# A two-layer decoder on one core: norms turned whole, native router products, work moved from GpSimd to ScalarE and TensorE

## The edit

- Norms one, two and five write the turned x once, in float32 (`xt_whole`); the third keeps halves; the fourth isn't turned.
- Routers multiply float32 tiles of tokens (stationary) by the gate (moving), with logits by tokens at once.
- ScalarE makes the expert pattern, the first four casts of the last experts' weights, the bf16 copy of x, and the high half of the third norm's weights; GpSimd's low half of these waits for the normed tiles.
- TensorE sums the masks in PSUM.
- x comes back from the first experts in four transfers; their block does not wait for them, and the statistics of the third norm wait for each.

```diff
-    def normalise(self, dve):
+    def normalise(self, dve, arrivals=None):
         for i in range(TILES):
+            if arrivals is not None and i % TPB == 0:
+                dve.wait_ge(arrivals[i // TPB], 16)
             dve.bn_stats(st[:, i, :], k.x[:, i, :]).then_inc(stats, 1)
...
-    def turn(self, pe):
+    def turn(self, pe, split=True):
             if i >= 4:
-                pe.wait_ge(low_out, i - 3)
+                pe.wait_ge(self.low_out if split else self.high_out, i - 3)
...
-    def split_high(self, act):
+    def copy_out(self, act, split=True):
+        to = k.xt[0] if split else k.xt_whole
...
 class Router:
     def multiply(self, pe, norm):
-        pe.wait_ge(self.weights.gate_split, 2)
-        for half in range(2):
-            pe.wait_ge(norm.low_out, TILES // 2 * (half + 1))
+        pe.wait_ge(self.weights.gate_in, 16)
+        for t in range(TILES):
+            pe.wait_ge(norm.high_out, t + 1)
             for c in range(KC):
-                last = split_matmul(pe, k.ps[0:self.experts, 4 + half, :], [g[:, c, :] for g in gate_s], ...)
-        for t in range(TILES):
-            pe.wait_ge(self.out, t // 4 + 1)
-            last = pe.transpose(k.ps[:, 6, t * self.experts:(t + 1) * self.experts], ...)
+                last = pe.matmul(k.ps[:, 6, t * self.experts:(t + 1) * self.experts],
+                                 k.xt_whole[:, c, t * P:(t + 1) * P], gate_w[:, c, :], start=c == 0, stop=c == KC - 1,
+                                 skip_group_check=True)
...
 def layernorm(nc, k, name, ...):
         def _(dve):
-            norm.normalise(dve)
+            norm.normalise(dve, arrivals)
+            if split:
                 norm.split_low(dve)
...
 def cross0(nc, k, io, weights):
-                    pe.wait_ge(whole, b + 1)
-                        last = pe.matmul(k.ps[0:DC, b, 0:S], k.kv[:, b * TPB + c, :], p32[:, c, b * S:(b + 1) * S],
+                        last = pe.matmul(k.ps[0:DC, b, 0:S], k.kv[:, b * TPB + c, :], k.xt_whole[:, c, b * S:(b + 1) * S],
-                    dve.tensor_tensor(p32[:, :, tok], k.xt[0][:, :, tok].bitcast(F32), k.xt[1][:, :, tok].bitcast(F32),
-                                      ALU.add).then_inc(whole, 1)
...
 def experts0(nc, k, io, tables):
-                sp.dma_start(k.x[:], tables.total[0:TOKENS, :].rearrange("(t p) c -> p t c", p=P)).then_inc(x_back, 16)
-                sp.wait_ge(x_back, 16)
+                for b in range(B):
+                    sp.dma_start(k.x[:, TPB * b:TPB * (b + 1), :],
+                                 tables.total[S * b:S * (b + 1), :].rearrange("(t p) c -> p t c", p=P)).then_inc(k.x_back[b], 16)
...
 def attention1(nc, k, io):
+            def convert(act):
+                act.wait_ge(w_in, 16 * 7)
+                act.activation(w[0][:], w32[:], ACT.Copy).then_inc(w_split, 1)
             def prepare(pool, norm):
-                pool.wait_ge(w_in, 16 * 7)
-                pool.tensor_tensor(w[0][:], w32[:], k.one[:].rearrange("p (a c) -> p a c", a=1)
-                                   .broadcast_to([P, KC, NW + VB]), ALU.mult).then_inc(w_split, 1)
                 pool.wait_ge(w_split, 1)
+                pool.wait_ge(norm.normed, TILES)
                 pool.tensor_tensor(w[1][:], w32[:], w[0][:].bitcast(F32), ALU.subtract).then_inc(w_split, 1)
-            layernorm(nc, k, "ln3", fetch, prepare)
+            layernorm(nc, k, "ln3", fetch, prepare, convert, arrivals=k.x_back)
...
 def cross1(nc, k, io, weights):
-        def prepare(pool):
-            weights.clear_spread(pool)
-            pool.wait_ge(mask_cast, 2)
-            for b in range(B):
-                pool.tensor_tensor(masked[:, TPB * b:TPB * (b + 1), :], query_32[:],
-                                   key_32[:, b:b + 1, :].broadcast_to([P, TPB, S]), ALU.add).then_inc(mask_set, 1)
         def convert(act):
+            act.activation(identb[:], k.ident[:], ACT.Copy).then_inc(mask_cast, 1)
             act.wait_ge(mask_in, 32)
-            act.activation(query_32[:], query_mask[:], ACT.Copy).then_inc(mask_cast, 1)
-            act.activation(key_32[:], key_mask[:], ACT.Copy).then_inc(mask_cast, 1)
-        layernorm(nc, k, "ln4", fetch, prepare, convert)
+            act.activation(query_far[:], query_mask[:], ACT.Copy, scale=MASKED).then_inc(mask_cast, 1)
+            act.activation(key_far[:], key_mask[:], ACT.Copy, scale=MASKED).then_inc(mask_cast, 1)
+        layernorm(nc, k, "ln4", fetch, weights.prepare, convert, split=False, turned=False)
-                weights.prepare(pool)
+            def _(pe):
+                pe.wait_ge(mask_cast, 3)
+                for b in range(B):
+                    for t in range(TPB * b, TPB * (b + 1)):
+                        pe.matmul(far(t), identb[:], query_far[:, t % TPB, :], start=True, stop=False, skip_group_check=True)
+                        last = pe.matmul(far(t), identb[:], key_far[:, b, :], start=False, stop=True, skip_group_check=True)
+                    last.then_inc(mask_set, 1)
             def _(act):
                     act.activation(scores[:, t, :], scores[:, t, :], ACT.Exp, bias=nmax[:, t:t + 1]).then_inc(exped, 1)
+                weights.spread_out(act)
             def _(dve):
-                dve.wait_ge(mask_set, B)
                     link(dve.tensor_tensor(scores[:, tiles, :], scores[:, tiles, :], k.xn[:, tiles, :], ALU.mult))
-                    link(dve.scalar_tensor_tensor(out=scores[:, tiles, :], in0=masked[:, tiles, :], scalar=MASKED,
-                                                  in1=scores[:, tiles, :], op0=ALU.mult, op1=ALU.add))
+                    dve.wait_ge(mask_set, b + 1)
+                    link(dve.tensor_tensor(scores[:, tiles, :], scores[:, tiles, :],
+                                           k.ps[:, b, :].rearrange("p (t s) -> p t s", t=TPB), ALU.add))
...
 class Experts1Weights:
-    def clear_spread(self, pool): ...
-    def prepare(self, pool): ...
+    def prepare(self, pool, norm):
+        pool.tensor_tensor(self.pattern[:], self.k.ident[:, 0:E1], self.k.ident[:, E1:P], ALU.add).then_inc(self.pattern_set, 1)
+        pool.memset(self.h[1][:], 0.0).then_inc(self.zeroed, 1)
+    def spread_out(self, act):
+        act.wait_ge(self.pattern_set, 1)
+        act.activation(self.spread[:].rearrange("p (e r) -> p e r", e=E1),
+                       self.pattern[:].rearrange("p (e o) -> p e o", o=1).broadcast_to([P, E1, H1]), ACT.Copy)\
+           .then_inc(self.spread_set, 1)
+    def convert(self, act):
+        act.sem_inc(self.cast_done, RING)
         for j in range(RING):
-            pool.wait_ge(self.weights_in[j], 16)
-            self.cast(pool, j)
+            act.wait_ge(self.weights_in[j], 16)
+            act.activation(self.w[:, j, :], self.staged[:, j, :], ACT.Copy).then_inc(self.cast_done, 1)
+    def finish(self, act, norm):
+        act.wait_ge(norm.high_out, TILES)
+        act.activation(self.xb[:], self.x_whole[:], ACT.Copy).then_inc(self.x_cast, 1)
...
 def experts1(nc, k, io, out, weights):
-                pool.memset(h[1][:], 0.0).then_inc(zeroed, 1)
-                pool.tensor_tensor(xb[:], k.xt[0][:].bitcast(F32), k.xt[1][:].bitcast(F32), ALU.add).then_inc(x_cast, 1)
+                pe.wait_ge(weights.spread_set, 1)
```

More of the change, by code:

```diff
@@ L194, in _ @@
                            .then_inc(high_out, 1)
-                norm.split_high(act)
+                norm.copy_out(act)
             @block.vector
@@ L212, in _, with norm_tensors @@
                 norm.split_low(dve)
-def norm_tensors(nc, k, scope):
+def norm_tensors(nc, k, scope, whole=True):
     k.norms += 1
@@ L221, in norm_tensors @@
     k.xt = [scope.enter_context(nc.sbuf_tensor(f"xt{s}_{k.norms}", [P, KC, TOKENS], F32R)) for s in range(2)]
+    k.xt_whole = scope.enter_context(nc.sbuf_tensor(f"xt_whole_{k.norms}", [P, KC, TOKENS], F32)) if whole else None
 class LayerNorm:
@@ L255, in split_low @@
                               k.xt[0][:, :, i * P:(i + 1) * P].bitcast(F32), ALU.subtract).then_inc(low_out, 1)
-    def turn(self, pe):
-        k, normed, turned, low_out = self.k, self.normed, self.turned, self.low_out
+    def turn(self, pe, split=True):
+        k, normed, turned = self.k, self.normed, self.turned
         for i in range(TILES):
@@ L265, in turn @@
             last.then_inc(turned, 1)
-    def split_high(self, act):
+    def copy_out(self, act, split=True):
         k, turned, high_out = self.k, self.turned, self.high_out
+        to = k.xt[0] if split else k.xt_whole
         for i in range(TILES):
             act.wait_ge(turned, i + 1)
-            act.activation(k.xt[0][:, :, i * P:(i + 1) * P],
+            act.activation(to[:, :, i * P:(i + 1) * P],
                            k.ps[:, i % 4, 0:KC * P].rearrange("p (a c) -> p a c", a=KC), ACT.Copy)\
@@ L276, with __init__ @@
 class Router:
-    def __init__(self, nc, k, name, weights, experts, own):
-        sem = lambda what: stage_semaphore(nc, k, f"{name}_{what}")
```

(140 more changed lines are left out.)

## The program it belongs to

```python
x = x + _L0_attn_ref(_layernorm(x), ...)              # 3 heads, width 256
x = x + _L0_xattn_ref(_layernorm(x), ctx_512, ...)    # p @ kv @ kv.T, norm, softmax
x = x + _L0_ffn_ref(_layernorm(x), ...)               # 16 experts, top 4, float32
x = x + _L1_attn_ref(_layernorm(x), ...)              # 16 heads, triangular solve
x = x + _L1_xattn_ref(ctx_512, ctx_512, attn_mask, key_padding_mask, _layernorm(x), ...)
x = x + _L1_ffn_ref(_layernorm(x), ...)               # 64 experts, top 8, bfloat16
```

```python
scores = scores * qc_score
mask = attn_mask[None, :, :] | key_padding_mask[:, None, :]
scores = jnp.where(mask, -jnp.inf, scores)
return jax.nn.softmax(scores, axis=-1)
```

## Where the time went without the edit

| What | Value |
|---|---|
| Median of 3 runs | 1114.93 us |
| The profiled execution, its span | 1115.71 us, 1113.9 us |
| Busy: TensorE, VectorE, ScalarE, GpSimd | 835.0, 675.4, 408.4, 361.9 us |
| First norm: first statistics to the first instruction behind it on VectorE | 116.41 to 128.40 us |
| Second norm with the first router | 157.84 to 174.29 us |
| x back and third norm, to the first product of the projections | 470.51 to 499.47 us |
| Fourth norm | 872.94 to 890.77 us |
| Second cross attention | 890.77 to 922.01 us |
| Fifth norm with the second router | 922.55 to 939.03 us |
| Top-8 weights, to the first turn of the weights | 939.03 to 951.25 us |

### Its profile

One profiled execution on the slowest core, in us unless ns is written; L12 is line 12 of the kernel. 1 busy time (PEld: TensorE's weight loads), 2 busy tenths in 40 slices (PEclk: granted clock), 3 DMA queues, 4 the chain that ended last, 5 costly groups with the idle time before them and its releaser, 6 DMA issues. The chain is left out here.

```text
span 1113.9 us, 20437 instructions
## 1 busy us (share of the span) xinstructions
PE 835.0 (75%) x6974; PEld 576.3 (52%) x6987; DVE 675.4 (61%) x1641; ACT 408.4 (37%) x1150; POOL 361.9 (32%) x555
## 2 busy tenths in 40 slices
PE   8899513999999999627776595997647203899997
PEld 4799411666666666416554464765425202455554
DVE  3478697344454453065348474574746697788887
ACT  2433131333333333213787464564200111344543
POOL 0200101344544544234455441540000371244442
PEclk9999655999999999959898688587575656899999
DMA  4000261366456423226853354004020201144441
GB/s 143 6 1 1 79 215 51 90 160 182 109 139 146 102 44 50 44 63 86 161 87 54 70 78 77 3 2 77 3 39 3 104 0 57 49 126 127 125 125 52
DMA packets 99451, 87.06 MB, mean 78 GB/s; under 512 B 54150, under 2 KB 88070, under 8 KB 99110
## 3 DMA queue, kind: packets, MB, share of 16 engines
q1 hardware_dynamic: 90342, 73.22, 26.6%
q0 software_dynamic: 9024, 12.71, 6.5%
HBM read 61.85 MB, written 15.93 MB: 70 GB/s over the span
## 5 line engine op out<-in xcount | busy, mean ns | idle before, releaser
L899 PE MATMUL ps<-e_w,e_xgt 128*128 x376 | 158.7, 545 | 1.4 <-ACT e_xgt L950 1.4
L1621 ACT ACTIVATE a_e<-ps,a_nmax 128x128 f32<-128x128 f32 (+1 forms) x256 | 104.4, 422 | 97.1 <-DVE a_nmax L1664 97.0
L264 PE MATMUL ps<-ident,xn 128*128 128x128 f32 x96 | 22.0, 402 | 121.5 <-DVE xn L246 116.1
L1664 DVE TENSOR_REDUCE a_nmax<-ps 128x2 f32<-128x256 f32 (+1 forms) x128 | 65.3, 552 | 74.3 <-PE ps L1478 73.6
L848 POOL DMA_INDIRECT e_total<-e_y,e_ids x47 | 75.3, 1601 | 86.6 <-DMA e_total<-e_y,e_ids 49.6
L1899 POOL TENSOR_TENSOR e_wb<-e_staged,one 128x768 bf16<-128x768 f32 x48 | 72.1, 1504 | 88.7 <-PE ps L1992 88.7
L920 PE MATMUL ps<-e_w,e_ht 128*128 x376 | 89.5, 381 | 1.1 <-ACT e_ht L959 0.8
L840 POOL DMA_INDIRECT e_xg<-e_rows,e_ids x47 | 50.3, 1070 | 120.9 <-DVE e_ids L1056 114.1
L899 PEld LDWEIGHTS ps<-e_w,e_xgt 128*128 128x128 f32 x376 | 68.5, 192 | 40.8 <-issue 38.4
L1053 DVE COPY e_id_back<-ps 128x2 f32<-128x2 f32 x47 | 7.5, 159 | 134.8 <-PE ps L878 134.8
L1490 PE MATMUL ps<-ident,a_e 128*128 128x128 f32 x384 | 68.8, 328 | 25.1 <-ACT a_et L1641 24.0
(11 more groups left out here) (275 smaller groups left out, 1789.9 us busy)
## 6 DMA issues: line engine op xcount, KB each, us to landing
e_staged<-in_e_w SPq DMA_DIRECT2D x48, 384.0 KB, 3.0
a_lt<-a_et SPq DMA_DIRECT2D x54, 128.0 KB, 6.2
e_w<-in_e_gate SPq DMA_DIRECT2D x16, 384.0 KB, 3.7
e_w<-in_e_up SPq DMA_DIRECT2D x16, 384.0 KB, 4.7
e_w<-in_e_down SPq DMA_DIRECT2D x16, 384.0 KB, 4.9
a_lt<-a_dqk SPq DMA_DIRECT2D x18, 128.0 KB
a_de<-a_dg SPq DMA_DIRECT2D x16, 128.0 KB, 6.2
a_blk<-a_de SPq DMA_DIRECT2D x4, 512.0 KB, 4.5
```

Source lines behind the costliest of these rows:

```text
L899: last = pe.matmul(k.ps[:, 2 * (b % 2) + m, 0:H0], xgt[:, b % 2, c, :], w[:, bass.ds(expert_of[b] % W0RING, 1), at:at + H0].rearrange("p a ...
L1621: last = act.activation(e[:, at % 2, i, cols], bank[:, cols], ACT.Exp, bias=nmax[:, kind, head + i, t:t + 1], accum_out=den[:, kind, b % 2 ...
L1664: dve.tensor_reduce(nmax[:, kind, head:head + 2, t], pair[:, :, cols], AX.X, ALU.max, negate=True)\
```

## A guess before measuring

Stages run one after another behind block barriers, bounded by VectorE, which GpSimd holds up. Gains of 9 + 14 + 9 + 3 + 1.3 + 3 = 39 us give 1076 us, range 1068 to 1086.

## On the chip

New time over old: 0.9648, so faster.

The changed kernel takes 1072.75 us (median of 4 runs, 1068.24 to 1077.23), the kernel before 1113.85 us beside it; the ratio is 0.9648, 95% interval 0.9611 to 0.9685. In the two profiled executions, of which that of the changed kernel is the slowest of its four (1077.23 us), the span falls from 1113.9 to 1075.5 us, by 38.4 us. VectorE's busy time falls from 675.4 to 631.4 us, GpSimd's from 361.9 to 324.3 us; ScalarE's rises from 408.4 to 414.9 us only.

What follows compares the result with a forecast made beforehand.

Steps and rivals of the forecast that it cites:

- main cause: In the stages touched, VectorE is busiest and held up by GpSimd: a 128x512 product takes 6.30 us instead of 0.70.
- The second cross attention: Up to the first row sum, 22.7 us shrink to about 8.8 us, ScalarE's pattern hidden under VectorE's loop: 14 us gained.
- The fourth norm: Without GpSimd's work and the unused transposes it hands over near 881.7 instead of 890.77: 9 us gained.
- The top-8 weights: The 3.86 us subtraction falls to 0.7 once the bf16 copy of x leaves GpSimd: 3 us gained.
- The third norm: Statistics follow x's four arrivals and GpSimd's first cast no longer stretches xn; ends near 490 instead of 499: 9 us.
- The first norm: VectorE's low halves, ending at 128.08, and the sum ahead of the first product vanish: 3 us gained.
- The routers: 32 small float32 products each cost as before but begin 1 us earlier: 0.5 us second norm, 0.8 fifth.
- The fear that the weights come late for ScalarE: In the third norm, weights arriving late for ScalarE would partly eat the 9 us gain.
- The feared side: Weights and scores queue ahead of x; ScalarE's ordered casts and copies block every stage: 1120 us; slower given 0.01.

## Looking back

### Why the prediction was right, and where a step missed

The forecast was 1076 us (1068 to 1086), 39 us less; measured were 1072.75, 41.1 us less, and in the profiled executions 38.4 us less. Its main cause stands: GpSimd's instructions over SBUF held up VectorE's, and the change moved them to engines beside which VectorE's operations kept their length. By the traces about 28.5 of the 38.4 us are this hold: 14.12 in the second cross attention, 5.76 in the fourth norm, 5.47 in the third and 3.15 at the top-8 weights. For the first two, runs with GpSimd's work put back show it; the last two rest on the traces alone. That the sum came so near is in part luck: the third norm, the first norm and the fifth norm's router fell short by 1.6, 0.9 and 1.4 us, and against them stood 1.9 us more in the second norm's router and 1.6 us ahead of the first norm that nobody forecast.

**The second cross attention, forecast 14 us, measured 14.12.** It was read from one operation that took 6.30 us beside GpSimd and 0.70 us alone. With the expert pattern alone back on GpSimd the stage grew from 17.66 to 25.55 us; with the pattern, the mask sums and the first casts back, and the mask read from SBUF again, it took 31.76 us, against 31.78 in the kernel before. VectorE runs equally many operations in all of these, so nothing of the gain came from VectorE doing less. The Trainium skill says the same of the cause ("SBUF — State Buffer", section "SBUF: two separate sides"): the port pair that the two engines share is "an **exclusive lock**, not a bandwidth split", held for a whole instruction by whichever starts first. The trace agrees: a product that began 0.06 us ahead of a GpSimd selection took 0.69 us, the next product, begun while that selection ran, 4.42. The section "Who interferes with whom" of that page of the Trainium skill says that reductions do not contend on this chip; the maxima beside the selections took 0.69 us.

**The fourth norm, forecast 9 us, measured 9.13.** The forecast took the norm to run undisturbed and unturned, two causes in one number. The traces part them: 5.76 us were gained ahead of xn, where GpSimd's fill and mask sums had held five steps, and 3.37 us behind it. With the turning alone put back the norm took 12.01 us instead of 8.70, 3.31 us more. With GpSimd's work put back it took 15.42, but 0.88 us of that are a fill that GpSimd did not have there in the kernel before. The hold is the larger part.

**The top-8 weights, forecast 3 us, measured 3.15.** The subtraction fell from 3.86 to 0.69 us once the bf16 copy of x was ScalarE's. No run separated this.

**The third norm, forecast 9 us, measured 7.43.** The step that failed was that the statistics would follow the arrivals of x, once the block no longer waited 10 us for it. The 10.28 us between the issue of the transfer and the statistics were not all x. In the kernel before x landed 5.3 us after its issue, and then a block cleared semaphores. In the changed kernel the clearing runs while x arrives, and sets the start itself: 8.32 us, so 1.96 us were gained there and not more. With that block taken out the statistics started 4.15 us behind the issue and ran through without a wait for a transfer. The forecast also had x landing near 480; by the transfer's own duration it had landed at about 475.8 (470.51 and 5.3). The other half of the step held in size, 5.47 us, but its reading was partly wrong: not GpSimd's first cast had stretched xn to 5.91 us, but its second pass over the weights, for the low half; the first had held the step ahead of xn, for 2.80 us instead of 0.17. The change removed both holds, as ScalarE casts and the second pass waits for xn. The fear that the weights come late for ScalarE did not come true (its cast ended at 480.89, and its copies of the turned tiles followed at once), but the waiting pass of GpSimd now ends the norm, 0.36 us behind VectorE. Two steps of the norm are still held beside GpSimd's preparation of constants, 0.66 and 0.42 us long instead of 0.17.

**The first norm, forecast 3 us, measured 2.07.** The forecast took VectorE's low halves and the sum ahead of the first product to vanish. They did, but the term was too large: the low halves had ended 3.3 us behind xn, and now TensorE's turns (3.67 us for 8 tiles) and the copies behind them set the end, 1.9 us behind xn, which was not counted.

**The routers, forecast 0.5 and 0.8 us, measured 2.40 and -0.60.** The forecast took 32 small products to cost as much as the router's products before, and to begin 1 us earlier. They began 0.8 us earlier in both norms, but from the first product to the block's end it took 1.6 us less in the second norm and 1.4 us more in the fifth, because the cost hangs on the granted clock. In the second norm's router the clock was granted at 0.92 of full speed and the products took 3.94 us. In the fifth norm's it stayed at 0.50 (1.2 GHz) throughout, behind 3.5 us of turns at the same level, and they took 6.93 us. Of four variants of the changed kernel three ran the same 32 products of the fifth norm at 0.79 to 0.84 in 4.38 to 4.58 us, and their fifth norms took 14.54 to 14.74 us instead of 17.08; the fourth, with the fourth norm turned again, had 0.50 and 6.93 us like the changed kernel. Time multiplied by granted clock lies between 3.4 and 3.7 us in all of them, so the loss in the fifth norm goes with the clock and not with the number of products, as far as one trace of each kernel tells. Why the clock rises in one and not in the other is open.

**Ahead of the first norm, no gain forecast, 1.61 us measured.** The code up to there does the same work in both kernels. The same 72 products of the first self attention took 18.21 us in the trace of the kernel before, where the granted clock was 0.57 between 38 and 42 us, and 16.60 us in that of the changed kernel, where it was 1.00. Why the clock differed there is open.

**The feared side**, ScalarE as the new last engine, did not come: its pattern took 5.31 us, close to the 5.4 estimated, and ended 2.3 us ahead of VectorE's loop.

### What to carry to other kernels

When a VectorE operation takes several times its usual length, look at what GpSimd runs at that moment; idle time before it will show nothing, as the hold counts as busy time. Work that nobody waits for was not free on GpSimd where it lay in SBUF beside operations on VectorE's path; here ScalarE took the pattern without lengthening the stage, and TensorE the mask sums in PSUM for a wait of 0.43 us. Before counting a wait as gained, look for what ends next behind it: of the 10.3 us that seemed to be a transfer the transfer took 5.3, and the block of semaphore clears behind it cost 4.2 us where it was taken out of the changed kernel.

### What the runs showed of the hardware

The hold works both ways: a product of 0.69 us that began 0.06 us ahead of GpSimd's first selection left that selection at 6.27 us instead of 5.77. Four held operations over 128x512, in two kernels, ended 0.54 or 0.55 us behind the end of a selection. VectorE operations that read one operand from PSUM, and maxima over SBUF, ran beside the selections at their full 0.69 us. A fill that reads nothing (5.22 us long) left the statistics and their aggregation alone, at 2.71 and 0.62 us, but stretched the step behind them, on 128x8 elements, from 0.17 to 1.92 us. The 56 semaphore clears (counted in the code) of one stage boundary cost 4.17 us with their block, an estimate of at most about 75 ns each.
